# V's last weight chunk split into probability tiles, the second pair's operands loaded during V, and the second pass's rows behind the row biases

## The edit

- Chunk 8 is split into a new slot 4 (tiles 24 to 26, probability tiles and stages 0 and 1), after a wait for those stages' last stores. ScalarE does that behind the last key tile instead of ahead of it.
- As slot 0 is then free when the K projections end, SP loads `Q2`, codes and keys of buffer 1 in V, right behind those of pair 0 (seven DMAs, 2.5 MB), instead of at and behind V's end.
- The second pass's set is made like the later ones: `load_channels(l, 1)` at `v_dead` 4 (256 KB), three copies by ScalarE in pass 0's step 1, ahead of the row of maxima. Its biases are loaded behind `bias_loaded[0][1]`, that is behind pass 0's last row biases. The `load_km` that stood there comes before it.
- Pass 0's broadcast is cut into two halves, one for each part of the set.

```diff
-    return (SET - 1) * ((PASSES[0] - 2) * l + n - 2)
+    return (SET - 1) * ((PASSES[0] - 1) * l + n - 1)
...
-    return {PAIR_CHUNKS[0]: "left", PAIR_CHUNKS[1]: "right", QKV_CHUNKS - 1: 0}.get(j, j % 2)
+    return {PAIR_CHUNKS[0]: "left", PAIR_CHUNKS[1]: "right", QKV_CHUNKS - 1: 4}.get(j, j % 2)
...
-            if n < 2:
-
-                engine.wait_ge(v_dead, CT * l + 2 * (e + 1))
+            if n == 0:
+
+                engine.wait_ge(v_dead, CT * l + 2)
             else:
 
                 engine.wait_ge(ring_copied, copies_before(l, n + 1))
...
-                if n > 1:
+                if n > 0:
 
                     sp.wait_ge(ring_copied, copies_before(l, n) + (2, 3)[i])
-                elif i == 0:
+                else:
                     rows = high_queries(l, n).rearrange("r (v s) -> r v s", v=1)
-                    sp.dma_start(dst[CHANNELS], rows.to_broadcast([HD, SET, S])).then_inc(set_loaded[e][0], 16)
+                    sp.dma_start(dst[CHANNELS, BB * i:BB * (i + 1), :], rows.to_broadcast([HD, BB, S])).then_inc(set_loaded[e][i], 16)
...
-                keys = g == 0 and p + 1 < PAIRS
+                keys = g == 0 and 0 < p < PAIRS - 1
...
                 load_score_codes(0)
                 load_keys(0)
 
+                sp.wait_ge(mt_done, 2 * CT * (l + 1))
+                load_q2(l, 1)
+                load_score_codes(1)
+                load_keys(1)
...
                 sp.wait_ge(v_dead, CT * l + 4)
+                load_channels(l, 1)
+
+                sp.wait_ge(max_done, steps_before(l, 1) + STEPS // 2)
+                load_km(3 if l == 0 else 5)
+
+                sp.wait_ge(bias_loaded[0][1], 16 * use_of(l, 0))
                 for i in range(2):
                     load_set_part(l, 1, i)
-
-                sp.wait_ge(v_dead, CT * (l + 1))
-                load_q2(l, 1)
-                load_score_codes(1)
...
+                if n == 0 and u == LATE:
+                    for i in range(SET - 1):
+                        copy_channels(l, 1, i)
                 if u == LATE and n + 1 < PASSES[l]:
                     row_out(l, n + 1)
...
-                    if m > 2:
+                    if m in (3, 4):
                         w_high(l, m + 3)
                     key_high(l, m)
+
+                for i in range(2):
+                    act.wait_ge(stage_stored[i], stored_after(l, last_of_stage(i)))
+                w_high(l, QKV_CHUNKS - 1)
```

More of the change, by code:

```diff
@@ L701, in scores @@
                 if u in (0, 2):
-                    pe.wait_ge(set_loaded[i][u // 2], 32 * use_of(l, n) + (0 if u else 16 * (l + 1)))
+                    pe.wait_ge(set_loaded[i][u // 2], 32 * use_of(l, n) + (0 if i else 16 * (l + 1)))
                 if u in (4, 6):
@@ L999, in copy_channels @@
                 if i == 0:
-                    act.wait_ge(channels_loaded, 16 * ((PASSES[0] - 2) * l + n - 1))
+                    act.wait_ge(channels_loaded, 16 * ((PASSES[0] - 1) * l + n))
                 copy(ring[:, first + i, :], ring[:, first + SET - 1, :].bitcast(F32)).then_inc(ring_copied, 1)
```

## What the kernel has to compute

```
qkv    = gn(x) @ Wqkv (+ bias in layer 1)          # q, k, v: (48 heads in all, 1024, 64)
rel_h  = einsum('bhwc,hkc->bhwk', q, Rh)           # from the 32 x 32 relative row positions
rel_w  = einsum('bhwc,wkc->bhwk', q, Rw)           # and column positions
scores = q @ k.T / 8 + rel_h[..., :, None] + rel_w[..., None, :]
out    = softmax(scores) @ v
x      = x + out @ Wproj + bproj
```

## Baseline

| | us |
|---|---|
| median of 3 runs | 764.87 (764.47 to 765.87) |
| the profiled execution | 763.38 |
| its slowest core's span | 761.6 (core 0) |
| spans of cores 0, 2, 5, 6 | 761.6, 761.3, 761.5, 761.0 |
| spans of cores 1, 3, 4, 7 | 757.2, 757.3, 757.2, 756.6 |

### Profiler output for the unedited kernel

The page is one execution under the profiler, slowest core; times in us unless marked ns, Lnnn a source line. Parts: engine busy times, 40 slices in busy tenths (PEclk is TensorE's granted clock), DMA queues, the critical chain, the costliest instruction groups (busy, mean ns, idle before and its releaser), DMA issues.

```text
span 761.6 us, 9280 instructions; the slowest of 8 cores (756.6 to 761.6 us)
## 1 busy us (share of the span) xinstructions
PE 735.0 (97%) x3482; PEld 503.9 (66%) x3482; DVE 469.4 (62%) x526; ACT 327.6 (43%) x437; POOL 214.0 (28%) x145
## 2 busy tenths in 40 slices
PE   1899999999899999999999999999999999999998
PEld 0688888889555555555554688688888975555456
DVE  4865842026577887887877763874310566878682
ACT  0623533111455666556667520524321035655750
POOL 0122223000344444444444030150420023444500
PEclk9999999999999999999999999999999999999999
DMA  8288589756754666465625542177767389975622
GB/s 244 63 255 270 152 238 332 216 181 156 230 182 141 202 139 207 122 215 136 210 91 181 194 160 76 56 188 220 252 214 244 88 261 292 246 229 172 172 97 83
DMA packets 62237, 141.00 MB, mean 185 GB/s; under 512 B 10320, under 2 KB 28880, under 8 KB 60240
## 3 DMA queue, kind: packets, MB, share of 16 engines
q1 hardware_dynamic: 57584, 135.38, 58.8%
q0 software_dynamic: 2880, 4.87, 2.4%
q10 hardware_dynamic: 1728, 0.15, 0.2%
HBM read 105.47 MB, written 35.13 MB: 185 GB/s over the span
## 4 chain that ended last, share of the span: by engine, by line
PE 94%; DMA 3%; DVE 1%; issue 1%; SPq 0%; POOL 0%; ACT 0%; DVEq 0%; ACTq 0%; POOLq 0%
PE ps L724 17%; PE ps L652 15%; PE ps L654 15%; PE ps L653 15%; PE ps L692 10%; PE ps L711 9%; PE ps L714 9%; DMA R<-r_scratch 2%; PE ps L804 2%; DMA attn<-in_x 2%; PE ps L738 1%; PE ps L772 0%; PE ps L811 0%; DVE images L1285 0%; SPq L421 0%
## 5 line engine op out<-in xcount | busy, mean ns | idle before, releaser
L1136 DVE TENSOR_REDUCE nmax<-ps 128x1 f32<-128x1024 f32 x144 | 175.9, 1224 | 135.4 <-PE ps L692 135.2
L965 ACT ACTIVATE R_float<-ps 128x1024 f32<-128x1024 f32 x144 | 142.2, 1023 | 123.6 <-PE ps L714 123.5
L652 PE MATMUL ps<-R 128*128 128x512 f32 (+1 forms) x456 | 168.0, 368 | 2.3 <-DVE R L1292 2.3
L654 PE MATMUL ps<-R 128*128 128x512 f32 (+1 forms) x456 | 167.2, 367 | 0.0
L653 PE MATMUL ps<-R 128*128 128x512 f32 (+1 forms) x456 | 167.0, 366 | 0.0
L724 PE MATMUL ps<-R_float,images 128*64 128x512 f32 x576 | 139.0, 604 | 0.0
L652 PEld LDWEIGHTS ps<-R 128*128 128x128 f32 x456 | 85.7, 188 | 22.6 <-issue 7.8
L1425 POOL TENSOR_TENSOR accs<-accs,R_float 128x1024 f32<-128x1024 f32 x32 | 76.7, 2396 | 82.9 <-DVE accs L1155 82.9
L692 PE MATMUL ps<-Kmax,R 128*128 128x512 f32 x288 | 96.7, 418 | 0.0
L711 PE MATMUL ps<-R 128*128 128x512 f32 x288 | 92.7, 403 | 4.0 <-DMA R<-r_scratch 4.0
L653 PEld LDWEIGHTS ps<-R 128*128 128x128 f32 x456 | 85.7, 188 | 14.9
(11 more groups left out here) (74 smaller groups left out, 782.8 us busy)
## 6 DMA issues: line engine op xcount, KB each, us to landing
wraw<-in_wqkv SPq DMA_DIRECT2D x18, 768.0 KB, 7.7
R<-r_scratch SPq DMA_DIRECT2D x54, 256.0 KB, 4.6
k_scratch<-R SPq DMA_DIRECT2D x12, 1024.0 KB, 5.9
R<-k_scratch SPq DMA_DIRECT2D x24, 512.0 KB, 6.7
R<-q_scratch SPq DMA_DIRECT2D x18, 512.0 KB, 5.7
R<-q_scratch SPq DMA_DIRECT2D x32, 256.0 KB, 4.1
q_scratch<-R SPq DMA_DIRECT2D x12, 512.0 KB, 8.9
r_scratch<-R SPq DMA_DIRECT2D x24, 256.0 KB, 6.4
```

The lines of the kernel that those rows point to most:

```text
L652: pe.matmul(out, a[0], b[0], start=first, stop=False)
L654: return pe.matmul(out, a[1], b[0], start=False, stop=last)
L965: act.activation(probs[u], D(u % 2), ACT.Exp, scale=SCALE).then_inc(probs_ready, 1)
L1136: dve.tensor_reduce(nmax[:, n % 2, j:j + 1], D(1) if spare and j % 2 else D(2), AX_X, ALU.max, negate=True).then_inc(max_taken, 1)
```

## Expected

PE, working 97% of the span, was taken as the bound, losing time to row-bias waits in pass 0. Ending them, -4.4 us, and +0.6 at DVE gave -3.8: 764.87 to 761.1 us, range 759.6 to 763.8.

## On the chip

About level: a run takes 0.38% less time than it did.

| | median of 22 runs, us | ratio to before, 95% interval |
|---|---|---|
| before | 764.99 | 1 |
| after | 762.35 | 0.9962 (0.9952 to 0.9972) |

The change makes the kernel 2.9 us faster (764.99 x 0.0038, interval 2.1 to 3.7), where 3.8 was forecast.

The account below looks back on a forecast made before the run.

Parts of the forecast that it names:

- The waits for the row biases go: Pass 0, both layers: with both loads moved, row biases land in 2.7 us instead of 7.1, and PE's two waits vanish.
- What that is worth, 4.4 us: Gain from ending pass 0's two waits: the end moves from 761.6 to 757.2, the mean of cores 2 and 5.
- 2.5 MB into V cost nothing: V: the added loads end at about 171, load_qm lands at 173 to 174, needed at 178.00; slack 4 us, cost 0.
- The late split cost nothing: Chunk 8's split ends at some 145.6, keys are wanted at 164.41 and chunk 8 at 167; cost 0.
- The copies on ScalarE: Pass 0: three copies delay exponentials, DVE's addition and maximum, then PE; bounds 0 to 1.2 us a layer, 0.3 taken, 0.6 total.
- that shift: Pass 0: GpSimd's row issue moves 3 us; its additions have several us before probabilities are overwritten; cost 0.
- The second set behind the row biases cost nothing: Pass 1's set lands at 203.1, its row of maxima at 205.5, needed at 206.7; slack 3.6 and 1.2, cost 0.
- The third waits: Row-bias waits in a layer's last pass, untouched by the change: 0.94 us on core 2, core 5 assumed alike.
- the first (a new small wait, DVE at its full 1.2): Rival: pass 0's waits shrink but stay, or DVE costs its full 1.2 us; time 763.0, chance 0.14.
- The third, with the set late for pass 1: Rival: the second pass waits for its set, issued last, 6.7 us a layer; slower, 773.9, chance 0.08.
- a doubling at worst: GpSimd's small DMA beside SP's backlog: at worst 5.4 us, a wait of 0.5; set aside for the trace's 7.1.

Follow-up runs that it names:

- experiment 1: Changed kernel, but the second pass's set as before (1 MB broadcast and biases at v_dead 4, no ScalarE copies in pass 0): ratio 0.9919 to before.
- experiment 2: Changed kernel, but chunk 8 in slot 0, buffer 1's queries and codes at v_dead 6, keys in pass 0: ratio 1.0051 to before.
- experiment 4: Changed kernel, but in the first pass GpSimd adds step 2's even probabilities before issuing the row of maxima: ratio 0.9938 to before.
- experiment 7: Kernel of experiment 1 plus three ScalarE copies between dead tiles in pass 0's step 1, nothing waiting for their data: ratio 0.9945 to before.

## Looking back

### Why the prediction was right, and where its sum was not

The direction and the mechanism were right: 762.35 was measured beside 761.1 forecast, inside 759.6 to 763.8. Step by step:

- **The waits for the row biases go.** Right on every core; the landing falls from 7.1 us to 2.5. But the step took both removals as needed. Experiments 1 and 2 show that either is enough.
- **What that is worth, 4.4 us, was too small.** The kernel of experiment 1, which has this gain and no cost, is 6.2 us under before (4.7 to 7.6). Cores 2 and 5, on which the sum was made, kept clock 1.000 in that execution; in two more of before the slowest core was at 0.998. The clock's 1.5 us, seen on core 0 in the earlier trace rows, belonged in the sum at least in part. So did a wait that its one trace doesn't have, that of pass 1 in layer 1 (1.8 us and lost clock on the slowest core of the second trace), which no kernel with the keys in V shows. How much of the 1.8 us between 6.2 and 4.4 each of them makes isn't shown, and chance may have a part: PE's first wait, for the input, alone was 15.3 to 15.7 us on the four late cores of that execution and 13.7 to 14.5 on the others.
- **2.5 MB into V cost nothing.** Right. The slack was 2.8 us where 4 were forecast, as the rate was 240 to 270 GB/s and not the 297 of the earlier trace rows.
- **The late split cost nothing.** Right: chunk 8 is done long before its use, and no wait in V appears.
- **The copies on ScalarE: the mis-sized term.** 0.6 us were forecast for the two layers, 1.0 + 1.2 = 2.2 measured. The chain (exponentials late, then DVE's addition, then the maximum) and the instruction that waits were named; within the bounds of 0 to 1.2 a layer I took a value near the lower end. It lies under what the prediction's own rows give: the maximum done at 204.2 at the earliest and PE free at 203.7 make 0.5 a layer at least. What was left out is GpSimd: the same copies delay its row issue, and with it its first addition, into DVE's. I priced that shift at nothing, because I looked only for who needs GpSimd's result. The Trainium skill has the rule for it, "SBUF — State Buffer", section "SBUF: two separate sides": a DVE instruction with two SBUF inputs and a GpSimd instruction that reads SBUF take a shared port pair by an exclusive lock, and the later one is blocked entirely. The trace agrees: 1.78 us beside GpSimd, 1.23 without (experiment 4). With its 0.5 a layer the forecast would have stood near its upper bound.
- **The second set behind the row biases cost nothing.** Right, with less room than said: its bias rows took 5.9 us and the row of maxima 5.5 on core 0, not 3.6 and up to 5.1, as both went out together at 198 to 200. They were in at 205.8, and the scores start at 208.2.
- **The third waits** were taken as untouched by the change, at 0.9 us. That isn't shown, and the size was wrong. In the layers' last passes one core waits at most 1.0 us in the three traces of before, 2.5 and 2.3 in the two of the changed kernel, on the core that sets the time both times, and 1.3 and 1.4 in those of experiment 1's kernel. They move from core to core and execution to execution; no run tells whether the change makes them longer.

Net: about 6.2 gained by experiment 1's ratio, 2.2 paid at DVE, 4.0 left, and 2.9 (2.1 to 3.7) measured. Both errors of size were made in the same sum with opposite signs, and it is luck that they largely cancel. The remaining 1 us lies within the intervals; whether the longer waits of the last passes take part in it stays open.

Of the rivals, the first (a new small wait, DVE at its full 1.2) comes nearest to what happened, with the difference that the row biases' wait vanished. The third, with the set late for pass 1, did not come about, but experiment 2 shows how near it is: take the keys out of V and the same order costs 2.7 to 5.3 us at 641.

The best version is therefore half of the change: the V loads with the old set, 0.9919 to 1 for before, 0.9957 to 1 for the changed kernel (0.9919 / 0.9962).

### What to carry to other kernels

When several transfers crowd one moment, move them one at a time: here either removal ended the wait, and the second only brought its own price. Look also at what else the moved transfers held up: at pass 1 of layer 1 the kernel before has a wait, most likely for its keys, that only two of its three traces show. An engine at 44% can still have no room in one cycle, so price what is inserted at the busiest chain behind it, DVE with 0.17 us idle. And when an instruction moves on GpSimd, look at what DVE does in its new place, not only at who needs its result.

### What the runs showed of the hardware

- A 128x1024 addition with two SBUF inputs on DVE took 1.78 us while GpSimd added, 1.23 without it; it ended 1.09 us after GpSimd's. In layer 1, and in experiment 7 at both places, it ended 1.09 to 1.10 us after GpSimd's too, and took 1.54 to 1.70. A maximum on DVE, which reads PSUM, took 1.22 beside a GpSimd addition (experiment 4, core 0, at 195.63), as elsewhere.
- A DMA of 128 KB issued by GpSimd took 2.4 to 2.6 us with SP's queue empty, 2.9 to 4.0 with 1 MB issued just ahead of it and 5.4 to 7.1 (layer 0, first trace) with 2.5 MB ahead, over the eight cores. The Trainium skill, "DMA: Bandwidth & Descriptors", section "Queues, rings and completion order", has each DMA engine alternate between its queues packet by packet. The prediction's estimate from it, a doubling at worst, takes the packets of both queues as equally long; on core 0 the time nearly tripled (7.1 beside 2.5).
- Behind waits of TensorE of 2.99 and 2.68 us the granted clock was 0.59 from 199 to 203 and 0.50 from 200 to 203; behind core 0's wait of 1.32 us no matmul slowed. Between them it didn't go by the length of the wait: the clock over the next 3 us was 0.62 behind 1.61 us (before's second trace, core 3, at 197.30), but 1.00 behind 2.32 (first trace, core 2, at 199.60) and behind 3.27 (experiment 2, core 6, at 635.36).
